# Splitting and quantising weights inside the stages that use them, in a fused attention and FFN kernel

## Chip, cores and metric

One Trainium2 chip, one core. The metric is the device time of one execution in microseconds. The engines are called TensorE (PE, its weight loads PEld), VectorE (DVE), ScalarE (ACT), GpSimd (POOL) and SyncE (SP, which issues every DMA of this kernel).

## What is computed

A block of cross attention and a quantised FFN over x and ctx, both (8, 512, 512) in f32, each part added to its input:

```python
x = x + xattn(layernorm(x), ctx, ctx, Wq, bq, Wk, bk, Wv, bv, Wo, bo)   # 16 heads of 32, RoPE on q and k, causal
x = x + ffn(layernorm(x), w_gate, w_up, w_down)                          # 512 -> 1536 -> 512

def ffn(x, w_gate, w_up, w_down):
    x = act_qdq(x)                                  # 16 bits, one scale for the whole tensor
    up = act_qdq(x @ lpbq_dequant(w_up).T)          # weights: 4 bits, one scale for each block of 32
    gate = act_qdq(x @ lpbq_dequant(w_gate).T)
    gate = act_qdq(gate * fixed_qdq_u16(sigmoid(gate)))
    return act_qdq(gate * up) @ lpbq_dequant(w_down).T
```

A scale over a whole tensor needs that tensor complete; so the FFN goes in stages over all 8 tiles (a tile is one batch row, 512 x 512), and its intermediates go through DRAM.

## The kernel before

Every f32 product is made of f16 parts: an operand is split into a high part (a cast, on ScalarE) and a low part (the rest, on VectorE), and TensorE does three products, high with high, high with low and low with high, so that a 128 x 512 output bank takes 12 matmuls.

Three stages follow each other, each a block of five engine programs, with a barrier between blocks:

- **Weight stage** (`weight_stage`). It loads the four attention weight matrices (`attn_w`), and splits each into `W[m][:, 0]` and `W[m][:, 1]` in SBUF. Then it quantises the gate weights in 6 pairs of 128 x 512 pieces: load, block tops, scale, reciprocal, integers, dequantised values on VectorE; transposes on TensorE through an identity matrix that GpSimd makes (`memset`, `affine_select`); high part on ScalarE, low part on VectorE; store to the DRAM scratch `wf_parts`.
- **Attention** (`attention_stage`). All engines walk one list of steps. `TURN` is that list for one turn, with offsets to the tile a step works on (a tile's work is spread over several turns), and `attention_order` unrolls it from turn -3 on, which leaves out steps of tiles that do not exist; each engine takes its own kinds of step in the order of the list and waits on semaphores for the rest. Step kinds that matter here: `load_x`, `load_c`, `ln` (statistics on VectorE), `rstd` (GpSimd, with `pow`), `norm`, `x` (transposes), `x_high`, `x_low`, `c_high`, `c_low`, `qk` (eight products), `take` (bank to SBUF, ScalarE), `rot`, `mul`, `sum` (RoPE; `mul` on GpSimd), `high`, `low`, `stack` (12 DMAs that lay out parts for the scores), `v`, `v_take`, `scores`, `max`, `exp`, `ex`, `pv`; and at a tile's end `out`, `bias` (GpSimd), `add`, `rstd2` (GpSimd), `nrm2`, `xn2`. The products share two PSUM banks; a bank is free when the take of its last product is done. GpSimd first makes the constants (`memset` and five `affine_select`, L491 to L507), for which TensorE waits. `x` of tile t has its own load; the next may go out when `x` of the last tile is through.
- **FFN** (`ffn_stage`). GpSimd makes its own identity, then does five `partition_all_reduce`, one for each scale. The first, of the tops of x, is needed before anything else: the scale gives the integers of x (`integers`), then high and low parts, then the gate products. The gate weights are read back from `wf_parts`. The gate stage walks 8 tiles x 4 chunks of 3 banks (`N` = 32 chunks, `IC` = 12 pieces a tile), tile after tile; ScalarE evacuates each bank, VectorE takes the top of each chunk (`staged_top`), SP stores it. Beside it the up and down weights are quantised in 12 pairs, every two and a half chunks (`W_AT`, `W_DONE`), by `weights`, `transpose_weights`, `weights_high`, `weights_low`. The up stage and the down stage follow.

The order in the gate stage is written out by hand in each engine's program.

## Time and profile before

| what | value |
|---|---|
| median of 3 runs | 1726.16 us (1724.85 to 1726.25) |
| the profiled execution's own time | 1725.05 us |
| its span | 1723.0 us |
| mean granted TensorE clock | 0.953 |
| TensorE matmul busy | 1499.1 us (87%) |
| VectorE busy | 1266.0 us (73%) |
| ScalarE busy | 904.8 us (53%) |
| GpSimd busy | 213.4 us (12%) |

The span runs from the first to the last instruction. A row of the timeline gives the start, the duration, the engine, the source line, what is written from what, and in brackets how long the engine had been idle and what released it. "issue" as a releaser means that the engine waited for nothing that the profile shows. Source lines are those of the kernel before.

### The profile page before, as it was taken

To read this page: it belongs to the slowest core of one execution; us is meant where nothing else is said; L and a number is where in the kernel's file an instruction comes from. 1 tells how busy PE (TensorE), PEld (TensorE's weight loads), DVE (VectorE), ACT (ScalarE), POOL (GpSimd) and SP (SyncE) were. 2 spreads that over 40 slices of the span, in tenths; PEclk is the share of its full clock that TensorE was granted. 3 is DMA by queue.
4 is the path that set the end of the run, shared out by engine and by line. 5 is a ranking of instruction groups with operands and counts; after the bars stand their busy time and mean duration, and the time that the engine had idled before them with its cause. 6 is when DMAs were issued, how large, how long until landed. Compare 5 with 4: busy or idle time off the path is not lost.

```text
span 1723.0 us, 24280 instructions
## 1 busy us (share of the span) xinstructions
PE 1499.1 (87%) x9104; PEld 718.1 (42%) x9104; DVE 1266.0 (73%) x2329; ACT 904.8 (53%) x1186; POOL 213.4 (12%) x287
## 2 busy tenths in 40 slices
PE   1389999999999999996499999999999700999997
PEld 1134445454545454443144444444444300444443
DVE  6497999999999998885255555389998988444341
ACT  2244555656565655453133333299979987534340
POOL 0232023232323231312100000000000000000000
PEclk9999999999999999998699999999999955999999
DMA  5422323233332332212545453467762489254442
GB/s 183 152 81 69 91 78 98 80 98 92 90 104 88 105 109 55 89 60 84 228 186 205 170 211 150 153 251 293 288 238 104 181 312 364 86 198 150 153 171 92
DMA packets 99525, 257.98 MB, mean 150 GB/s; under 512 B 13392, under 2 KB 38224, under 8 KB 95952
## 3 DMA queue, kind: packets, MB, share of 16 engines
q1 hardware_dynamic: 99408, 256.44, 42.5%
q8 instruction: 72, 1.18, 0.3%
q14 instruction: 45, 0.37, 0.1%
HBM read 142.87 MB, written 88.08 MB: 134 GB/s over the span
## 4 chain that ended last, share of the span: by engine, by line
PE 35%; issue 8%; ACT 5%; DMA 2%; DVE 1%; POOL 0%; SPq 0%; POOLq 0%; ACTq 0%; DVEq 0%
PE f_bank L895 20%; PE f_bank L1521 14%; ACT f_gq L1176 2%; DMA f_raw<-scratch_g_raw 1%; ACT f_stage L1158 1%; ACT f_size L1183 1%; PE f_bank L1487 1%; DMA f_res<-scratch_x 0%; ACT f_sig L1169 0%; DVE f_res L1461 0%; DVE f_gq L1386 0%; DVE f_oi L1444 0%; ACT f_xp L1143 0%; DVE f_peak_u L1329 0%; DVE f_xi L1294 0%
## 5 line engine op out<-in xcount | busy, mean ns | idle before, releaser
L1521 PE MATMUL f_bank<-f_w_up_down,f_op 128*128 128x512 f16 x1152 | 251.3, 382 | 95.0 <-DVE f_op L1454 95.0
L895 PE MATMUL f_bank<-f_xp,f_w_gate 128*128 128x512 f16 x1152 | 253.1, 381 | 20.3 <-DVE f_xp L1298 20.3
L675 DVE CUSTOM_DVE_ANT_0 a_sc<-a_sc,a_causal 128x512 f32<-128x512 f32 (+3 forms) x512 | 239.6, 514 | 41.2 <-PE a_sc L782 39.5
L895 PE MATMUL f_bank<-f_xp,f_w_up_down 128*128 128x512 f16 x1152 | 249.7, 379 | 4.5 <-ACT f_stage L1158 4.5
L599 ACT ACTIVATE a_pt<-a_sct 128x512 f32<-128x512 f32 x320 | 179.8, 592 | 113.2 <-PE a_sct L806 112.6
L1521 PEld LDWEIGHTS f_bank<-f_w_up_down,f_op 128*128 128x128 f16 x1152 | 113.2, 98 | 233.1 <-issue 98.8
L1158 ACT ACTIVATE f_stage<-f_bank 128x512 f32<-128x512 f32 x192 | 107.2, 592 | 179.0 <-PE f_bank L895 174.9
L895 PEld LDWEIGHTS f_bank<-f_xp,f_w_gate 128*128 128x128 f16 x1152 | 113.2, 98 | 155.4 <-issue 23.7
L895 PEld LDWEIGHTS f_bank<-f_xp,f_w_up_down 128*128 128x128 f16 x1152 | 112.3, 98 | 141.7 <-ACT f_stage L1158 5.5
L1329 DVE TENSOR_REDUCE f_peak_g<-f_stage 128x1 f32<-128x1536 f32 x32 | 56.1, 1752 | 111.0 <-ACT f_stage L1158 111.0
L532 POOL TENSOR_TENSOR a_rot<-a_rot,a_sin 128x512 f32<-128x512 f32 x64 | 91.2, 1432 | 364.5 <-DVE a_rot L653 364.5
L782 PE MATMUL a_sc<-a_ks,a_qs 96*128 96x512 f16 (+3 forms) x512 | 122.2, 304 | 10.4 <-DVE a_mx L675 8.1
L804 PE MATMUL a_sct<-a_qs,a_ks 98*128 98x384 f16 (+3 forms) x512 | 127.9, 302 | 0.2 <-ACT a_pt L599 0.2
L746 PE MATMUL a_proj<-Wo,a_aop 128*128 128x512 f16 x384 | 91.8, 392 | 10.7 <-DVE a_aop L702 10.7
L806 PE MATMUL a_sct<-a_mask_t,a_identb 128*128 128x128 bf16 x512 | 95.4, 220 | 0.0
L829 PE MATMUL a_o<-a_pt,a_v 128*32 128x512 f32 (+3 forms) x1024 | 94.7, 441 | 0.2 <-DVE a_rden L690 0.2
L746 PE MATMUL a_proj<-a_cp,Wk 128*128 128x512 f16 x384 | 91.8, 391 | 3.0 <-DVE a_xp L643 3.0
L829 PE MATMUL a_d<-a_pt,a_sel 128*32 128x512 f32 (+3 forms) x1024 | 92.5, 432 | 0.0
L1461 DVE SCALAR_TENSOR_TENSOR f_res<-f_bank,f_scalars,f_res 128x512 f32<-128x512 f32 x32 | 24.0, 749 | 91.9 <-DMA f_res<-scratch_x 81.9
L1169 ACT ACTIVATE f_sig<-f_gq,f_scalars 128x1536 f32<-128x1536 int16 x56 | 87.6, 1573 | 1.5 <-DVE f_sigq L1348 0.5
L746 PE MATMUL a_proj<-Wv,a_cp 128*128 128x512 f16 x384 | 88.3, 383 | 0.0
L746 PE MATMUL a_proj<-a_xp,Wq 128*128 128x512 f16 x384 | 87.8, 379 | 0.0
(160 smaller groups left out, 2263.9 us busy)
## 6 DMA issues: line engine op xcount, KB each, us to landing
f_u<-scratch_u_raw SPq DMA_DIRECT2D x62, 768.0 KB, 6.2
scratch_g_raw<-f_stage SPq DMA_DIRECT2D x32, 768.0 KB, 3.3
f_raw<-scratch_g_raw SPq DMA_DIRECT2D x32, 768.0 KB, 4.6
scratch_u_raw<-f_stage SPq DMA_DIRECT2D x32, 768.0 KB, 3.7
a_ks<-a_qkp SPq DMA_DIRECT2D x192, 64.0 KB, 2.0
a_qs<-a_qkp SPq DMA_DIRECT2D x192, 64.0 KB, 2.0
a_xt<-in_x SPq DMA_DIRECT2D x8, 1024.0 KB, 5.9
a_ct<-in_ctxT SPq DMA_DIRECT2D x8, 1024.0 KB, 6.1
```

Of the source, the lines that this page charges most:

```text
L532: pool.tensor_tensor(rot[:, i % 2], rot[:, i % 2], sin[:], ALU.mult).then_inc(s_mul, 1)
L599: act.activation(pt[:, EXP_UNITS[e]], sct[(at(s_tfull, "exp", t, g, e) - 1) % 2][:], ACT.Exp, scale=EXP_SCALE).then_inc(s_exp, 1)
L675: last = dve.tensor_tensor_reduce(bank[:, col:col + w], bank[:, col:col + w], causal[:, S - w:], 1.0, LOWEST, ALU.add, ALU.max, accum_out= ...
L746: last = pe.matmul(bank[:], left(a, c), right(z, c), start=n == 0, stop=n == 3 * C - 1)
L782: last = pe.matmul(bank[:, col:col + w], qs[0:KROWS, at_ring, j, sbt * P:w], ks[0:KROWS, at_ring, j, 0:w], start=True, stop=True)
L804: pe.matmul(bank[:, col:col + w], ks[0:MROWS, at_ring, j, tb * P:(tb + 1) * P], qs[0:MROWS, at_ring, j, tb * P:S], start=True, stop=False)
L806: last = pe.matmul(bank[:, col:col + P], identb[:], mask_t[:], start=False, stop=True)
L829: last = pe.matmul(dst[j * D:(j + 1) * D, tb * P:S], left, pt[:, u, col:col + w], start=tb == 0 and (dst is ps_o or g == 0), stop=tb == 2 ...
L895: last = pe.matmul(bank, left(a, c), right(z, c), start=n == 0, stop=n == 3 * chunks - 1)
L1158: act.activation(stage[n % 2][:, j], bank[:, r % RING], ACT.Copy).then_inc(s_evac, 1)
L1169: act.activation(sig[k % 2][:], gq[:, g // CH, g % CH], ACT.Sigmoid, scale=table[:, G_S:G_S + 1]).then_inc(s_sig, 1)
L1521: last = pe.matmul(bank[:, (i * ST + st) % 8].rearrange("p (r n) -> p r n", r=C), op[:, c, a, j, cols], w_down[:, rows_of, z, ic % C, :], ...
```

## The change

- The weight stage is gone. The four attention weight matrices are loaded and split inside attention: `w_load` (into space that `pt`, `att` and `v[1]` use later), `w_high`, `w_low`, in a hand-written list `OPENING` of steps of the first turn, ahead of the unrolled turns. Products and takes wait for the split they need. In `OPENING` the statistics of tile 1 (`ln`, 1) stand after the V split, and the O split stands last.
- The gate weights are quantised inside the gate stage: 18 pairs pass through it (`PAIRS`) instead of 12, the first six for the gate (`GATE_PAIRS`), straight into `w`; `wf_parts` is gone. The first eight chunks alternate between tiles 0 and 1 (`GATE_CHUNKS`), so that each weight piece serves two tiles when it comes. VectorE does the first pair ahead of the integers of tiles 0 and 1.
- One identity matrix, made in attention, serves both stages; the FFN's GpSimd program is five all-reduces.
- GpSimd does one more `partition_all_reduce` in attention, after `rstd2` of tile 6, on two unused columns of `power`, whose result nobody reads.

```diff
-def weight_stage(nc, wf, attn_w, wf_parts, W):
...
+
...
+    ("w_load", 0, 3), ("ln", 0), ("rstd", 0), ("c_high", 0), ("c_low", 0), ("w_high", 0, 0), ("w_low", 0, 0),
+    ("norm", 0), ("x", 0, 0), ("x_high", 0, 0), ("x_low", 0, 0), ("x", 0, 1), ("x_high", 0, 1), ("x_low", 0, 1),
+    ("x", 0, 2), ("x_high", 0, 2), ("x_low", 0, 2), ("x", 0, 3), ("x_high", 0, 3), ("x_low", 0, 3), ("load_x", 1),
+    ("w_high", 0, 1), ("w_low", 0, 1), ("qk", 0, 0), ("qk", 0, 1), ("qk", 0, 2), ("qk", 0, 3), ("take", 0, 0),
+    ("rot", 0, 0), ("mul", 0, 0), ("take", 0, 1), ("rot", 0, 1), ("mul", 0, 1), ("sum", 0, 0), ("high", 0, 0),
+    ("take", 0, 2), ("low", 0, 0), ("sum", 0, 1), ("rot", 0, 2), ("mul", 0, 2), ("high", 0, 1), ("low", 0, 1),
+    ("w_high", 0, 2), ("w_low", 0, 2), ("ln", 1), ("rstd", 1), ("stack", 0, 0), ("take", 0, 3), ("sum", 0, 2),
+    ("rot", 0, 3), ("mul", 0, 3), ("high", 0, 2), ("low", 0, 2), ("sum", 0, 3), ("high", 0, 3), ("low", 0, 3),
+    ("stack", 0, 1), ("w_high", 0, 3), ("w_low", 0, 3),
+)
+
+
 def attention_order():
...
+
+def attention_stage(nc, x, ctxT, attn_w, biases, rope, x1, xn2T, peak, ident):
 
...
+
...
+                    elif kind == "w_load":
+                        m = arg[0]
+                        sp.dma_start(raw[SPLITS[m]], attn_w["qkvo".index(SPLITS[m])]).then_inc(s_win[m], 16)
+                    elif kind == "tables":
+                        for dst, src in ((b_q, biases[0]), (b_k, biases[1]), (b_v, biases[2]), (b_o, biases[3]),
+                                         (cos, rope[0]), (sin, rope[1])):
+                            sp.dma_start(dst[:], src).then_inc(s_w, 16)
...
                         pool.tensor_tensor(shift2[:, 1, one], shift2[:, 0, one], rstd2[:, one], ALU.mult).then_inc(s_rstd2, 1)
+                        if (t, st) == (B - 2, ST - 1):
+                            after(pool, s_rstd, "rstd", B - 1)
+                            pool.partition_all_reduce(power[:, 1:2], power[:, 2:3], P, bass.bass_isa.ReduceOp.max).then_inc(s_const, 1)
...
+                    if kind == "w_high":
+                        m = SPLITS[arg[0]]
+                        act.wait_ge(s_win[arg[0]], 16)
+                        act.activation(W[m][:, 0], raw[m], ACT.Copy, scale=W_UP).then_inc(s_whi, 1)
...
                         after(act, s_pv, "pv", t, g, 2)
                         after(act, s_aolo, "ao_low", t - 1, g)
+                        after(act, s_wlo, "w_low", 0, SPLITS.index("v"))
                         act.activation(att[:, g], ps_o[:], ACT.Copy).then_inc(s_pvread, 1)
...
+                    elif kind == "w_low":
+                        m = SPLITS[arg[0]]
+                        after(dve, s_whi, "w_high", t, *arg)
+                        dve.scalar_tensor_tensor(W[m][:, 1], raw[m], W_UP, W[m][:, 0], ALU.mult,
+                                                 ALU.subtract).then_inc(s_wlo, 1)
...
+                        after(pe, s_wlo, "w_low", 0, SPLITS.index(m))
...
                     elif kind == "v":
                         cols = slice(arg[0] * P, (arg[0] + 1) * P)
+                        after(pe, s_wlo, "w_low", 0, SPLITS.index("v"))
                         product(next_bank("v", t, *arg), lambda a, c: cp[:, a, c, cols], lambda z, c: W["v"][:, z, c])
...
-W_AT = tuple(5 * q // 2 for q in range(IC))
-W_DONE = tuple(at + 2 for at in W_AT)
...
+FIRST_BANKS = ((0, 0), (0, 1), (1, 0), (1, 1), (0, 2), (1, 2))
+GATE_BANKS = FIRST_BANKS + tuple((n, j) for n in range(2, N) for j in range(PIECES))
+EVACUATED = tuple(max(r for r, (m, _) in enumerate(GATE_BANKS) if m == n) + 1 for n in range(N))
+TILE_DONE = tuple(max(r for r, (n, _) in enumerate(GATE_BANKS) if GATE_CHUNKS[n][0] == t) + 1 for t in range(T))
+
...
+W_AT = (0, 0, 0, 1, 2, 3) + tuple(6 + 2 * q for q in range(PAIRS - GATE_PAIRS))
+W_DONE = (0, 3, 5, 8, 11, 15) + tuple(3 * at + 5 for at in W_AT[GATE_PAIRS:])
+LOW_AT = (0, 0, 1, 2, 3, 5) + tuple(at + 1 for at in W_AT[GATE_PAIRS:])
+
...
+INT_LOW_AT = (0, 0, 7, 8) + tuple(4 * (t - 1) + 1 for t in range(4, T))
+HIGH_AT = (0, 0, TILE_DONE[0], TILE_DONE[1]) + tuple(PIECES * n for n in INT_LOW_AT[4:])
+XN_AT = (0, 0, 0, 0) + tuple(n + 1 for n in INT_AT[2:T - 2])
 
...
+                load_weights(0)
                 load_xn(0)
-                for c in range(CH):
-                    pieces = slice(c * PIECES, (c + 1) * PIECES)
-                    sp.dma_start(w[:, pieces].rearrange("p k a c n -> p k (a c n)"),
-                                 wf_parts[pieces].rearrange("k p a n -> p k (a n)")).then_inc(s_w[c], 16)
                 load_xn(1)
-                for q in range(3):
-                    load_weights(q)
+                load_weights(1)
+                load_weights(2)
+                load_xn(2)
+                load_weights(3)
+                load_xn(3)
                 store_x(0)
+                store_x(1)
+                load_weights(4)
                 for n in range(N):
-                    t, c = n // CH, n % CH
+                    t, c = GATE_CHUNKS[n]
                     store_chunk(n, g_raw[t, c])
-                    if c == 0 and t + 2 < T:
-                        load_xn(t + 2)
-                    if c == 1 and t + 1 < T - 2:
-                        store_x(t + 1)
...
+                    if n >= 2 * CH and c == 0 and t < T - 2:
+                        store_x(t)
+                    for q in range(5, PAIRS):
+                        if n == W_AT[q - 3]:
                             load_weights(q)
...
             def _(pool):
-                pool.memset(ident[:], 0.0).then_inc(s_id, 1)
-                pool.wait_ge(s_id, 1)
-                pool.affine_select(out=ident[:], in_=ident[:], compare_op=ALU.not_equal, fill=1.0, base=0,
-                                   pattern=[[-1, P]], channel_multiplier=1).then_inc(s_id, 1)
                 for n, col in enumerate((X_MAX, G_MAX, F_MAX, U_MAX, O_MAX)):
                     pool.wait_ge(s_ready, n + 1)
                     pool.partition_all_reduce(table[:, col:col + 1], table[:, TOP:TOP + 1], P, RMAX).then_inc(s_max, 1)
+
...
                 def weights_high(q):
                     act.wait_ge(s_wt, q + 1)
                     for k in range(2):
-                        act.activation(w_next[:, 2 * q + k, 0].rearrange("p c n -> p (c n)"), wbank[:, k],
+                        act.activation(weights_of(q, k)[:, 0].rearrange("p c n -> p (c n)"), wbank[:, k],
                                        ACT.Copy, scale=W_UP).then_inc(s_whi, 1)
...
                 high(0)
-                for n in range(N):
-                    if n % CH == 1 and n // CH + 1 < T:
-                        high(n // CH + 1)
-                    if n in W_DONE:
-                        weights_high(W_DONE.index(n))
-                    evacuate(n)
+                weights_high(0)
+                high(1)
+                for r, (n, j) in enumerate(GATE_BANKS):
+                    if r in HIGH_AT[2:]:
+                        high(HIGH_AT.index(r, 2))
+                    if r in W_DONE[1:]:
+                        weights_high(W_DONE.index(r))
+                    evacuate(r, n, j)
...
+                    dve.wait_ge(s_evac, EVACUATED[n] if n < N else PIECES * (n + 1))
...
+                weight_scales(0)
+                weights(0)
                 integers(0)
+                integers(1)
+                weights_low(0)
+                integers_low(0)
+                integers_low(1)
+                weight_scales(1)
+                weights(1)
                 for n in range(N):
-                    if n % CH == 1 and n // CH + 1 < T:
-                        integers(n // CH + 1)
-                    if n in W_AT:
-                        weights(W_AT.index(n))
-                    if n in W_DONE:
-                        weights_low(W_DONE.index(n))
+                    here = W_AT.index(n, 2) if n in W_AT[2:] else None
+                    if here is not None:
+                        weight_scales(here)
+                    if n in LOW_AT[1:]:
+                        weights_low(LOW_AT.index(n, 1))
+                    if here is not None:
+                        weights(here)
+                    if n in INT_AT[2:]:
+                        integers(INT_AT.index(n, 2))
+                    if n in INT_LOW_AT[2:]:
+                        integers_low(INT_LOW_AT.index(n, 2))
                     staged_top(n, peak_g)
...
-                for t in range(T):
-                    pe.wait_ge(s_lo, t + 1)
-                    for ic in range(IC):
-                        n = t * CH + ic // PIECES
-                        if ic % PIECES == 0 and n in W_DONE:
-                            transpose_weights(W_DONE.index(n))
-                        if t == 0 and ic % PIECES == 0:
-                            pe.wait_ge(s_w[ic // PIECES], 16)
-                        projection(t * IC + ic, w, ic, t % 2)
-
-                pe.wait_ge(s_wlo, 2 * IC)
+                for r, (n, j) in enumerate(GATE_BANKS):
+                    t, c = GATE_CHUNKS[n]
+                    ic = c * PIECES + j
+                    if r in W_DONE:
+                        transpose_weights(W_DONE.index(r))
+                    if t < 2:
+                        pe.wait_ge(s_wlo, 2 * (ic // 2 + 1))
+                    if ic == 0:
+                        pe.wait_ge(s_lo, t + 1)
+                    projection(r, w, ic, t % 2)
+
+                pe.wait_ge(s_wlo, 2 * PAIRS)
...
-
-            W = [until_ffn.enter_context(nc.sbuf_tensor("W" + m, [P, 2, C, E], F16)) for m in "qkvo"]
-            weight_stage(nc, wf[0:IC].rearrange("(n k) p c -> n k p c", k=2), attn_w,
-                         wf_parts.rearrange("(n k) p a c -> n k p a c", k=2), W)
-            attention_stage(nc, x, ctxT, W, [b_qkv[0], b_qkv[1], b_qkv[2], b_o], rope, x1, xn2T, peak_x)
...
+        peak_x, ident = sb("peak_x", [P, ST], F32), sb("ident", [P, P], F32)
+        attention_stage(nc, x, ctxT, attn_w, [b_qkv[0], b_qkv[1], b_qkv[2], b_o], rope, x1, xn2T, peak_x, ident)
+        ffn_stage(nc, wf, xn2T, x_int, g_raw, u_raw, w_down, x1, out, peak_x, ident)
```

## Rows read from the trace of the kernel before

**Rows 1.** stretches: busy us (count) of five engines, granted clock, DMA share, GB/s

```profile
150.00:700.00 550.00, 548.76 (x4301) 275.24 (x4300) 513.25 (x1387) 315.08 (x554) 148.48 (x174) 1.00 0.30 89
...
832.00:851.00 19.00, 0.00 (x0) 0.00 (x0) 2.80 (x6) 1.91 (x1) 0.87 (x3) 0.50 0.84 322
```

**Rows 2.** timeline of the start: start us, us, engine, line, out<-in, [idle <-releaser]

```profile
0.74 12.43 SPq L122 DMA_DIRECT2D w_aw<-in_attn_w  x4
5.63 1.91 ACT L147 ACTIVATE Wq<-w_aw 128x2048 f16<-128x2048 f32 x1 [3.62 <-DMA w_aw<-in_attn_w]
7.57 2.29 DVE L165 SCALAR_TENSOR_TENSOR Wq<-w_aw,Wq 128x2048 f16<-128x2048 f32 x1 [7.57 <-ACT Wq L147]
8.58 1.91 ACT L147 ACTIVATE Wk<-w_aw 128x2048 f16<-128x2048 f32 x1 [1.04 <-DMA w_aw<-in_attn_w]
...
11.87 1.09 POOL L140 TENSOR_SCALAR_AFFINE_SELECT w_ident<-w_ident 128x128 f32<-128x128 f32 x1 [10.94 <-issue]
```

**Rows 3.** timeline of the opening of attention

```profile
59.55 0.10 POOL L491 MEMSET a_power<- 128x4 f32 x1 [46.59 <-POOLq L108]
59.57 0.39 SPq L447 DMA_DIRECT2D a_xt<-in_x  x1
...
67.71 0.26 POOL L514 TENSOR_SCALAR a_rstd<-a_mv 128x4 f32<-128x4 f32 x1 [5.39 <-DVE a_mv L635]
...
69.77 2.93 ACT L559 ACTIVATE a_xt<-a_xt,a_shift,a_rstd 128x512 f32<-128x512 f32 x4 [14.71 <-POOL a_shift L519]
...
72.84 1.94 PE L756 MATMUL a_proj<-a_ident,a_xt 128*128 128x128 f32 x8 [18.93 <-ACT a_xt L559]
...
80.28 7.52 PE L746 MATMUL a_proj<-a_cp,Wk 128*128 128x512 f16 x24 [2.98 <-DVE a_xp L643]
...
82.48 2.47 DVE L632 BATCH_NORM_STATS2 a_stats<-a_xt 128x6 f32<-128x512 f32 x4 [1.75 <-DMA a_xt<-in_x]
...
94.28 7.81 SPq L464 DMA_DIRECT2D a_ks<-a_qkp  x12
...
102.19 7.62 SPq L464 DMA_DIRECT2D a_qs<-a_qkp  x12
...
111.42 0.59 PE L782 MATMUL a_sc<-a_ks,a_qs 96*128 96x512 f16 x3 [0.31 <-DMA a_qs<-a_qkp]
```

**Rows 4.** timeline of the last turn of attention, GpSimd and VectorE

```profile
789.89 0.19 POOL L546 TENSOR_TENSOR a_shift<-a_shift,a_rstd 128x1 f32<-128x1 f32 x1
797.58 2.60 POOL L536 TENSOR_TENSOR a_res<-a_res,a_bo 128x512 f32<-128x512 f32 x2 [7.50 <-DMA a_res<-in_x]
...
811.63 0.69 DVE L708 SCALAR_TENSOR_TENSOR a_res<-a_proj,a_res 128x512 f32<-128x512 f32 x1 [5.39 <-PE a_proj L746]
```

**Rows 5.** timeline of the entry to the FFN

```profile
835.01 0.29 POOL L1130 TENSOR_SCALAR_AFFINE_SELECT f_ident<-f_ident 128x128 f32<-128x128 f32 x1
...
845.87 0.38 POOL L1134 PARTITION_ALL_REDUCE f_scalars<-f_scalars  x1 [10.56 <-issue]
...
851.44 18.01 PE L895 MATMUL f_bank<-f_xp,f_w_gate 128*128 128x512 f16 x72 [20.28 <-DVE f_xp L1298]
```

**Rows 6.** chain of waits in the gate stage: start us, us, what

```profile
869.45 0.87 PE f_bank L1487 x8
870.32 15.54 PE f_bank L895 x72
```

**Rows 7.** one weight pair on VectorE, timeline

```profile
852.37 1.22 DVE L1306 TENSOR_REDUCE f_wtop<-f_wraw 128x32 f32<-128x1024 f32 x1 [1.03 <-DMA f_wraw<-in_wf]
...
855.48 1.23 DVE L1317 TENSOR_TENSOR f_wdeq<-f_wint,f_wtop 128x1024 f32<-128x1024 int16 x1
```

**Rows 8.** groups by line, 850 to 1114 us: busy us, mean ns | idle before

```profile
L1329 DVE TENSOR_REDUCE f_peak_g<-f_stage 128x1 f32<-128x1536 f32 x32 | 56.1, 1752 | 111.0 <-ACT f_stage L1158 111.0
L1324 DVE SCALAR_TENSOR_TENSOR f_w_up_down<-f_bank,f_w_up_down 128x512 f16<-128x512 f32 x24 | 15.4, 681 | 0.0
...
L1148 ACT ACTIVATE f_w_up_down<-f_bank 128x512 f16<-128x512 f32 x24 | 13.0, 592 | 2.8 <-PE f_bank L1487 2.8
```

214 lines of the change are left out of this document (48 added, 166 removed).

## The prediction

> **What bounds the kernel now.** I read the stretches of the span first, then the timeline at the places that the change touches. Between 150 and 700 us TensorE is busy for 548.8 of 550 us and VectorE for 513 [rows 1]; in the gate stage the banks of matmuls stand end to end, with only weight transposes between them [rows 6]. The change goes inside the second of these, and shifts both. What it can shorten is the time in which TensorE does almost nothing: the weight stage ahead of attention (whose first load goes out at 59.57 us [rows 3]), the ramp from there to the first scores at 111.42 [rows 3], and the hole between attention and gate stage, 832 to 851 us, with no matmul and the granted clock at 0.50, the 1.2 GHz level [rows 1]. Everything behind the first scores and behind the first gate matmul keeps its order, so a shift there travels to the end undiminished. The sum is made against the profiled execution: span 1723.0, time 1725.05 us; the median of the three runs, 1726.16, lies 1.1 above it.
>
> **The opening: what goes.** The weight stage goes: attention starts 58.8 us earlier (59.57 less the 0.74 of the first load [rows 2, 3]). But its four splits of the attention weights come back inside attention, each 1.91 us on ScalarE and 2.29 on VectorE [rows 2]. The loads ahead (x, context, four weights of 1 MB each) land after 4.9 us for the first and 2.9 more for each further one, as ScalarE's starts at 5.63 and 8.58 show [rows 2]; so x and context are there by 9 us, the K weights by 12.
>
> **The opening: what comes first now.** GpSimd. Its first affine_select starts at 11.87 us after 10.94 us of idle without a releaser ("issue") [rows 2]; this looks like fetching code, and it stays, for the selects of attention become the first ones. Attention's constants took from 59.55 to 62.32, where the idle 5.39 ahead of 67.71 begins [rows 3]: now 0.7 + 2.8 + 10.9 + 0.8 (a first select lasts 1.09 instead of 0.29 [rows 2, 5]) = 15.2 us. Then statistics and normalisation, 5.1 us from 67.71 to the first transpose at 72.84 [rows 3]. One thing isn't seen: in those 5.39 us GpSimd waited for VectorE, and a second fetch, for the arithmetic, can hide there. It costs between 0 and 5.4 in the new order; I take 1.8, nearer the bottom, since nothing later in that stage shows a gap without releaser. First transpose at 22.1. From there to the first Q/K product it was 7.4 us, with the context split in between [rows 3]; without it four rounds of TensorE 1.0, ScalarE 0.6, VectorE 0.7 [rows 3, 8], overlapped in two banks, come to 4.9. The first product starts at 27.0 instead of 80.28: 53.3 saved there.
>
> **The opening: what is put in behind it.** From the first product to the first scores it was 31.1 us: RoPE on VectorE, then two queues of 12 stacking loads on SP, 7.8 and 7.6 us [rows 3]. The K split hides under GpSimd's constants, the Q split under the first product. The V split (2.3 on VectorE) and the next tile's statistics (2.5 and 0.3 [rows 3]), which lay under the first product before, now stand between the second and third RoPE piece: +5.1 on the way to the second stack. The O split stands on ScalarE ahead of the take of product 4, with the normalisation of tile 1 (2.9 [rows 3]) behind it, before takes 5 to 7, which free the banks of the last Q/K and V products, which TensorE has ahead of the first scores. That is 1.9 + 2.3 + 2.9 = 7.1, and I count 6.1 of it on the path, the second stack covering the rest. TensorE stands idle there for 8 us, and a bank of 12 matmuls takes 2.5 us more at the low level (72 matmuls took 18.01 us at the start of the gate stage, 15.54 later [rows 6, 5]): +2.5; and 0.8 for the changed order of takes and high parts. Sum 14.5. First scores at 72.6 instead of 111.42: **38.8 saved**. Bounds: 54 if nothing of it comes through, 31 if the unseen fetch is 5.4 and three banks are slow.
>
> **The tail of attention.** One all-reduce is put on GpSimd behind the statistics of tile 6, which end at 790.1 [rows 4]. Before the first all-reduce of today there are 10.56 us of idle without releaser, though a select had just run [rows 5]. So the fetch of 10.94 at the start did not serve the all-reduce; it looks as if what is resident holds one set of operations. No row shows the way back from all-reduce to arithmetic: it costs between 0 and 10.9, and I take 10.9, the length of the two fetches seen. Queued behind it on GpSimd are the bias additions of the last tile, and VectorE's add waits for them: 790.1 + 10.6 + 0.4 + 10.9 = 812.0, plus 1.3 for a bias = 813.3, where VectorE's add began at 811.63 [rows 4]. The 7.5 us in which GpSimd waited for a load there [rows 4] are the cover; it is gone, and 1.7 stick out. The next bias is ready 1.3 later, the next product 2.6 later, so by the second add the delay is 0.8, and that remains: **+0.8** (0 to 1.7).
>
> **The entry to the gate stage.** If the way back puts the all-reduce out, its fetch is paid again here; only the identity (0.5) and a little ahead of it are gone: -0.8. After the all-reduce came 5.2 us to the first matmul (scalars, integers, high part, low part) [rows 5]. Now VectorE does the first weight pair ahead of the integers, 852.37 to 856.71 = 4.3 us; ScalarE's two high parts (2 x 0.59) stand ahead of the low parts (2 x 0.68), and these ahead of the tile's low part [rows 7, 8]: 4.3 + 1.1 + 1.3 - 0.8 = **+5.9**. The transposes hide under the integers of two tiles and the high part. The raw weights, half a megabyte ahead of x in SP's queue, land in the shadow of the fetch; without the fetch they and x would be late by 2 to 3 us.
>
> **Inside the gate stage.** Eighteen pairs instead of twelve pass through it. Each is a gap of 0.87 us in the row of banks [rows 6]; the first now lies before the first matmul, so 5 x 0.87 = **+4.4**. VectorE must keep up: 4.3 + 1.4 for a pair and 1.75 for the top of a chunk [rows 7, 8] are 7.5 of the 8.6 us that three banks and a pair of transposes last. With tiles 0 and 1 side by side a pair serves four banks, and counting the first fifteen banks by these durations I find each pair's low parts ready before its bank is up: no stall. If this cover goes, a bank waits 2 us. Later one pair falls on two chunks.
>
> **Sum.** -38.8 + 0.8 + 5.9 + 4.4 = -27.7: 1725.05 - 27.7 = 1697.3, as a median (+1.1) 1698.4.
>
> On these fetches the Trainium skill says (GPSIMD Engine Reference, section 2.1, Instruction dispatch) that the first call into a freshly loaded kernel library costs about 6 us, with no instruction in the profile. By that figure entry and opening would each cost some 4.7 less and the tail nothing, an estimate of 1688; the gaps of 10.94 and 10.56 of this trace are longer, and the sum goes by them.
>
> **Rivals.**
> - *The all-reduce stays resident* through the bias additions. For it: within attention GpSimd passes from selects to arithmetic without a visible gap. Against: the gap ahead of the all-reduce comes straight after a select [rows 5]. Then the entry has no fetch, 10.56 less, of which 2.6 come back as waiting for the loads, and the tail costs nothing: 1698.4 - 7.9 - 0.8 = 1690. Chance 0.13.
> - *The splits hide*: stacks and idle engines swallow most of the 14.5 us, only 3 stay: 1687. Chance 0.1.
> - *The opening pays more*: the unseen fetch is 5.4 instead of 1.8, and two more banks run at the low level (+5): 1707. Chance 0.2.
> - *Slower than before*: in the opening of the gate stage TensorE stops at each pair for transposes, high parts and low parts in turn, and its clock stays at the low level while tiles 0 and 1 run side by side. A bank then takes 5.1 instead of 2.6 us; 11 of the 24 banks eat the gain of 27.7, all 24 add 61: 1759. Against it: the first three banks run without a stop in my count, and before, the second bank ran at full speed. Chance 0.03.
> - *It doesn't do what it says*: the start moves, but another bound keeps the first scores near 111: 1736. Chance 0.01.
>
> **Numbers.** Forecast 1698.4, chance 0.53. The range takes in the first three rivals and the bounds of the fetches: 1684 to 1709. A change of 0.2%, 3.5 us, is about what a measurement can tell. Faster by more: 0.95; within: 0.01; slower: 0.04.
>
> **What would show it.** A first select near 13 us, first transpose near 22, first product at 27, first scores at 70 to 75. At the end of attention an all-reduce after one long gap and the bias after a second. At the entry a gap of over 10 us before the all-reduce (gone, if the first rival holds), the first gate matmul 6 us later in its stage than before, then banks without a break. The prediction is wrong if scores start before 65 or after 80, or if TensorE's gate row has holes.

## The result and the profile after

The changed kernel takes 1696.96 us (median of 4 runs, 1694.99 to 1697.84), beside 1725.51 us for the kernel before (4 runs); the ratio is 0.9841, with an interval of 0.983 to 0.9853. The forecast was 1698.4 us, in a range of 1684 to 1709. The profiled execution of the changed kernel took 1694.99 us, with a span of 1693.1 (before: 1723.0) and a mean granted clock of 0.947.

Source lines in this part are those of the changed kernel, unless another is named. "..." stands for left-out rows.

**Five marks cut the span.** The first scores matmul; the first operation of VectorE in the FFN; the first gate matmul; the first up matmul; the first down matmul. The table gives the first mark and then the distance to each next one, in us, for the two kernels and for every experiment below. Each mark is the start of one row of the timeline.

| kernel | first scores | to FFN | to gate | to up | to down | span |
|---|---|---|---|---|---|---|
| before | 111.42 | 723.28 | 16.74 | 261.42 | 349.19 | 1723.0 |
| after | 71.48 | 722.61 | 20.13 | 269.82 | 349.46 | 1693.1 |
| no_early_reduce | 70.01 | 724.07 | 20.49 | 270.35 | 349.80 | 1694.7 |
| late_reduce | 70.61 | 723.00 | 14.42 | 269.19 | 349.71 | 1687.8 |
| low_part_first | 71.72 | 724.74 | 19.61 | 264.91 | 348.73 | 1689.6 |
| quiet_fetch | 74.77 | 722.71 | 20.74 | 269.50 | 349.89 | 1698.6 |
| gate_part_alone | 78.71 | 719.30 | 20.60 | 269.62 | 349.60 | 1699.0 |
| attention_part_alone | 108.44 | 724.64 | 16.33 | 260.43 | 349.82 | 1719.4 |
| x_first | 71.05 | 724.39 | 20.33 | 270.35 | 348.68 | 1695.4 |
| statistics_before_selects | 69.25 | 721.68 | 20.50 | 270.23 | 348.84 | 1690.6 |
| o_split_later | 68.08 | 724.27 | 21.18 | 269.94 | 349.79 | 1692.8 |
| weights_behind_fetch | 71.32 | 722.32 | 20.34 | 269.97 | 348.64 | 1692.8 |
| one_tile_at_a_time | 70.52 | 721.72 | 20.43 | 297.10 | 349.68 | 1719.7 |
| together | 68.25 | 721.24 | 15.50 | 265.58 | 349.62 | 1680.0 |

The table also shows how far a mark wanders by itself. Five kernels have the opening of the changed kernel unaltered (after, no_early_reduce, late_reduce, low_part_first, one_tile_at_a_time): their first scores lie between 70.01 and 71.72, their way to the FFN between 721.72 and 724.74. The gate stage wanders least: where its code is that of the changed kernel, 269.2 to 270.4. So a difference says something from 1.2 us on in the gate stage, from 1.7 at the first scores, and from 3 in attention. The way from the first product to the first scores lies between 42.85 and 44.37 in these five.

**The opening.** It gains 39.94 us. The timeline of the changed kernel has the rows that answer to [rows 2, 3]:

```profile
6.37 2.47 DVE L519 BATCH_NORM_STATS2 a_stats<-a_xt 128x6 f32<-128x512 f32 x4 [5.52 <-DMA a_xt<-in_x]
8.77 0.36 DVE L522 BATCH_NORM_AGGREGATE a_mv<-a_stats 128x2 f32<-128x6 f32 x4
...
13.43 2.34 POOL L378 TENSOR_SCALAR_AFFINE_SELECT ident<-ident 128x128 f32<-128x128 f32 x1 [11.16 <-issue]
...
16.87 0.26 POOL L390 TENSOR_SCALAR a_rstd<-a_mv 128x4 f32<-128x4 f32 x1
...
21.99 1.94 PE L648 MATMUL a_proj<-ident,a_xt 128*128 128x128 f32 x8 [21.99 <-ACT a_xt L442]
...
27.11 6.82 PE L638 MATMUL a_proj<-a_cp,a_Wk 128*128 128x512 f16 x24 [0.65 <-DVE a_xp L535]
...
42.86 2.29 DVE L526 SCALAR_TENSOR_TENSOR a_Wv<-a_att,a_Wv 128x2048 f16<-128x2048 f32 x1 [1.11 <-ACT a_Wv L433]
...
45.21 5.30 PE L638 MATMUL a_proj<-a_Wv,a_cp 128*128 128x512 f16 x12 [3.50 <-DVE a_Wv L526]
...
56.27 5.01 PE L638 MATMUL a_proj<-a_cp,a_Wk 128*128 128x512 f16 x12 [5.76 <-ACT a_tmp L457]
...
71.48 0.60 PE L676 MATMUL a_sc<-a_ks,a_qs 96*128 96x512 f16 x3
```

The reader is to see two things. GpSimd comes to its first select only after 11.16 us, and its arithmetic (L390) follows the selects without a gap, though VectorE had the statistics ready at 9.1 (L522). And behind the first product TensorE waits twice for the splits that now stand there, once for V and once for ScalarE, where the O split is 1.9 of the 5.76 us; each time the bank behind the wait takes 5 us here instead of the 2.75 of a bank at the full clock. The stretches of that time (the column ahead of the last two is the granted clock) show it falling from 1.00 to 0.69 and 0.67:

```profile
30.00:40.00 10.00, 10.00 (x47) 4.45 (x46) 6.70 (x13) 2.58 (x4) 2.88 (x2) 1.00 0.10 39
40.00:50.00 10.00, 6.50 (x20) 2.23 (x18) 8.77 (x18) 3.64 (x4) 3.72 (x4) 0.69 0.26 67
50.00:60.00 10.00, 4.24 (x11) 1.34 (x10) 5.43 (x7) 6.30 (x8) 3.57 (x4) 0.67 0.23 59
```

**The end of attention and the entry** [rows 4, 5]. GpSimd and VectorE:

```profile
754.38 0.38 POOL L425 PARTITION_ALL_REDUCE a_power<-a_power  x1 [5.80 <-issue]
762.15 3.31 POOL L412 TENSOR_TENSOR a_res<-a_res,a_bo 128x512 f32<-128x512 f32 x2 [7.40 <-issue]
...
802.18 0.38 POOL L1043 PARTITION_ALL_REDUCE f_scalars<-f_scalars  x1 [13.72 <-issue]
```

```profile
794.09 0.16 DVE L1197 TENSOR_REDUCE f_scalars<-peak_x 128x1 f32<-128x4 f32 x1 [3.87 <-PEq L312]
802.59 0.15 DVE L830 TENSOR_SCALAR f_scalars<-f_scalars 128x1 f32<-128x1 f32 x1 [8.34 <-POOL f_scalars L1043]
```

Three gaps without a releaser: ahead of the added all-reduce, ahead of the first arithmetic behind it, and again ahead of the all-reduce that the FFN needs. The added one did not keep its code resident: VectorE still waits 8.34 us.

**The gate stage** is 8.40 us longer. Of that 4.35 are the five more weight transposes (17 instead of 12 lie between the first gate and the first up matmul, 0.87 each as in [rows 6]). The rest is one hole, which the chain of waits shows, with start, duration and what was waited for:

```profile
880.55 0.89 PE f_bank L1420 x8
...
881.46 1.09 ACT f_w_up_down L1061 x2
...
882.58 0.04 DVE f_w_up_down L1246
...
883.87 0.85 DVE f_xi L1209
...
884.98 1.23 DVE f_xp L1215
...
886.25 3.87 PE f_bank L806 x10
```

Tile 2 is to start here. TensorE transposes a weight pair, ScalarE makes its high part, and VectorE, which has sat idle, makes the pair's low part first, then integers of tile 3, and only then the low part of tile 2, for which TensorE waits.

### The profile page after: what moved, and what is told of

Read it like the earlier page. It is cut to its first block, busy times and chain, and to the rows that moved or that the text cites. A ratio compares the mean times of both kernels' runs of the same rounds, so it can differ in the third digit from the quotient of the medians.

```text
span 1693.1 us, 24224 instructions
## 1 busy us (share of the span) xinstructions
PE 1498.7 (89%) x9104; PEld 715.6 (42%) x9104; DVE 1264.9 (75%) x2335; ACT 905.8 (53%) x1192; POOL 215.2 (13%) x284
## 4 chain that ended last, share of the span: by engine, by line
PE 40%; issue 7%; ACT 4%; DVE 1%; DMA 0%; SPq 0%; POOL 0%; POOLq 0%; ACTq 0%; DVEq 0%
PE f_bank L806 24%; PE f_bank L1455 14%; ACT f_gq L1089 2%; ACT f_stage L1069 1%; PE f_bank L1420 1%; ACT f_size L1096 1%; DMA f_res<-scratch_x 0%; ACT f_sig L1082 0%; DVE f_res L1396 0%; DVE f_gq L1321 0%; DVE f_xp L1215 0%; DVE f_oi L1379 0%; DVE f_xi L1209 0%; ACT f_xp L1056 0%; DVE f_peak_u L1251 0%
## 5 line engine op out<-in xcount | busy, mean ns | idle before, releaser
L567 DVE CUSTOM_DVE_ANT_0 a_sc<-a_sc,a_causal 128x512 f32<-128x512 f32 (+3 forms) x512 | 239.6, 514 | 40.5 <-PE a_sc L676 38.8
L638 PE MATMUL a_proj<-a_Wo,a_aop 128*128 128x512 f16 x384 | 91.2, 390 | 12.0 <-DVE a_aop L594 12.0
L638 PE MATMUL a_proj<-a_cp,a_Wk 128*128 128x512 f16 x384 | 92.2, 392 | 6.4 <-ACT a_tmp L457 5.8
L638 PE MATMUL a_proj<-a_Wv,a_cp 128*128 128x512 f16 x384 | 91.9, 395 | 3.5 <-DVE a_Wv L526 3.5
L638 PE MATMUL a_proj<-a_xp,a_Wq 128*128 128x512 f16 x384 | 87.8, 379 | 0.0
```

Source lines behind the costliest of these rows:

```text
L567: last = dve.tensor_tensor_reduce(bank[:, col:col + w], bank[:, col:col + w], causal[:, S - w:], 1.0, LOWEST, ALU.add, ALU.max, accum_out= ...
L638: last = pe.matmul(bank[:], left(a, c), right(z, c), start=n == 0, stop=n == 3 * C - 1)
```

## Experiments

**Was the added all-reduce worth anything?** Its result is used by nobody, so it can go.

```
-                        if (t, st) == (B - 2, ST - 1):
-                            after(pool, s_rstd, "rstd", B - 1)
-                            pool.partition_all_reduce(power[:, 1:2], power[:, 2:3], P, bass.bass_isa.ReduceOp.max).then_inc(s_const, 1)
```

> The changed kernel without the all-reduce added at the end of attention. Theory: that all-reduce costs nothing and brings nothing. In the changed kernel GpSimd shows a gap of 5.80 us ahead of it and 7.40 behind it, both under work that the end of attention does not wait for, and the fetch is paid once more at the entry to the FFN. So without it: the last turn's first bias addition goes back to about 6 us after the last statistics, the first add of the last tile stays 700 us behind the first scores, the entry (first FFN instruction of VectorE to first gate matmul) stays at 20.1 us within 1, time the same within 1 us. Rival: the early fetch makes the one at the entry cheaper (8.1 us now against 10.56 in the kernel before). Then the entry grows by 2.5 us to 22.6 and so does the time.

Measured: 1696.51 us in one run. The entry takes 20.49 us (20.13 with it). For the cost in attention I take the way from the last statistics of tile 6 on GpSimd (the row that answers to the first of [rows 4], at 748.39 and at 748.29) to the first FFN operation: 45.70 with the all-reduce, 45.79 without. As far as one run can tell, it neither helps nor costs. In this kernel the bias additions wait for their load until 756.74, with it they start at 762.15; the 5.4 us lie on an engine with room.

**The same all-reduce, one tile later**, behind the last arithmetic that GpSimd does in attention:

```
-                        if (t, st) == (B - 2, ST - 1):
+                        if (t, st) == (B - 1, ST - 1):
```

> The changed kernel with the added all-reduce moved to the very last GpSimd work of attention (behind the statistics of the last tile instead of the last but one). Theory: the code of the all-reduce stays resident only as long as no arithmetic follows, and its fetch can lie under the last stores and the barrier. The fetch starts at 788.5 us and ends near 795, and the all-reduce of the FFN then runs at once, near 795 instead of 802. The raw weights and x, issued at 794, become what is late: x at about 801. First gate matmul 4 us earlier than in the changed kernel (about 810), time 4 us less, about 1693 as a median. Rival 1: the barrier waits for GpSimd's fetch, and the gain is under 1 us. Rival 2: a fetch is paid at every block's first all-reduce anyway: no gain at all, the gap at the entry stays at about 8 us.

Measured: 1689.59 us, ratio to before 0.9796 (0.9779 to 0.9812). GpSimd:

```profile
792.87 0.38 POOL L425 PARTITION_ALL_REDUCE a_power<-a_power  x1 [6.38 <-issue]
793.87 0.35 POOL L1043 PARTITION_ALL_REDUCE f_scalars<-f_scalars  x1 [0.62 <-DVE f_scalars L1197]
```

The second all-reduce starts without a gap. The entry falls from 20.13 to 14.42 us. What became late next is the raw weights: VectorE waits 2.18 us for their load. And the block of attention ends 1.4 later (47.12 from the last statistics of tile 6 to the FFN, instead of 45.70), since its end now waits for the all-reduce. From those statistics to the first gate matmul it is 61.54 instead of 65.83: -4.3. The medians lie 7.4 apart, of which these marks show 4.3 and the spans 5.3; the rest is not traced to a place. So the mechanism of my first rival (the all-reduce stays resident) exists. In the changed kernel GpSimd does only arithmetic between the two all-reduces, so that is what put the code out, as far as these two kernels can tell.

**The hole ahead of tile 2.**

```
+                    if n == INT_LOW_AT[2]:
+                        integers_low(2)
                     if here is not None:
                         weight_scales(here)
...
-                    if n in INT_LOW_AT[2:]:
-                        integers_low(INT_LOW_AT.index(n, 2))
+                    if n in INT_LOW_AT[3:]:
+                        integers_low(INT_LOW_AT.index(n, 3))
```

> The changed kernel with one step of VectorE moved in the gate stage: the low part of tile 2 ahead of the low parts of the seventh weight pair and the integers of tile 3, all in chunk 7. Theory: in the changed kernel TensorE stands for 2.2 us before tile 2 (idle until VectorE's low part), because VectorE waits for the seventh pair's transposes and high parts first, and then runs a bank at the low clock level (3.8 us of waiting on ScalarE for the next bank instead of 2.0). With the step moved the hole is gone: gate stage 265.8 instead of 269.8 us, time 4.1 us less. Rival: only the idle 2.2 us goes, the slow bank has another cause: -2.2 us. Rival 2: the hole moves to the transposes of the next pair or to tile 3: no change.

Measured: 1692.01 us, ratio 0.9814 (0.9797 to 0.983). VectorE and TensorE of this kernel:

```profile
878.87 1.22 DVE L1215 TENSOR_TENSOR f_xp<-f_xi,f_xp 128x2048 f16<-128x2048 int16 x1
```

```profile
882.30 15.70 PE L806 MATMUL f_bank<-f_xp,f_w_gate 128*128 128x512 f16 x72
```

The low part is ready at 880.1, the six banks run through, and the gate stage takes 264.91 us: 4.9 less than 269.82. Only 4.1 of this is the hole. From the start of the pair of transposes ahead of it (880.39, here 881.43) to the first up matmul it is 203.65 us in the changed kernel and 199.55 here; the other 0.8 lies in the first three banks, 10.08 and 9.27 us, which the edit does not touch. Of the 4.1 the idle time was 2.24, and the slow bank behind it about 1.8 (ScalarE waits 3.81 us for it, and 1.91 to 1.99 for the next ones). That is the second part of the extra 8.40, to 0.1.

The opening of this kernel, whose code is that of the changed one, shows one thing more, its first two banks behind a wait:

```profile
45.48 2.76 PE L638 MATMUL a_proj<-a_Wv,a_cp 128*128 128x512 f16 x12 [3.50 <-DVE a_Wv L526]
56.54 4.98 PE L638 MATMUL a_proj<-a_cp,a_Wk 128*128 128x512 f16 x12 [8.29 <-ACT a_tmp L457]
```

V's bank runs at the full clock here, behind the same wait of 3.50 us, and TensorE waits 2.5 us longer for the next one. So V's slow bank in the changed kernel lies wholly under that next wait.

**What makes GpSimd's gaps long?** SyncE holds back its loads, at the start until GpSimd has run its first select, and at the FFN until the all-reduce is done:

```
+                sp.wait_ge(s_const, 12)
                 for kind, t, *arg in steps:
                     if kind == "load_x":
...
+                sp.wait_ge(s_max, 1)
                 load_weights(0)
                 load_xn(0)
```

> The changed kernel with SP holding its first loads of attention until GpSimd has made its first identity matrix, and its first loads of the FFN until the first all-reduce is done. So both fetches at these places run with no other transfer. Theory: the fetch takes 5.8 us when the DMA engines are quiet, as at the end of attention, and 8 to 11 when the big loads run beside it (11.16 and 8.1 in the changed kernel, 10.94 and 10.56 in the kernel before). So here: gap ahead of the first select about 6 us instead of 11.16, gap from the start of the FFN to its all-reduce about 6 instead of 8.1. Rival: the fetch at the very start of the program is long for a reason of its own, or depends on the code and not on the traffic: 11 and 8 stay. The time says nothing here (the loads come late: up to 10 us slower).

Measured: 1700.39 us in one run. GpSimd at the start, then VectorE at the entry:

```profile
9.53 0.28 POOL L379 TENSOR_SCALAR_AFFINE_SELECT ident<-ident 128x128 f32<-128x128 f32 x1 [7.26 <-issue]
```

```profile
803.85 0.15 DVE L831 TENSOR_SCALAR f_scalars<-f_scalars 128x1 f32<-128x1 f32 x1 [6.21 <-POOL f_scalars L1045]
...
807.17 1.22 DVE L1227 TENSOR_REDUCE f_wtop<-f_wraw 128x32 f32<-128x1024 f32 x1 [2.77 <-DMA f_wraw<-in_wf]
```

The stretches give the load of the DMA engines (the last column but one) beside the gaps, first of the changed kernel, then of this one:

```profile
2.30:13.40 11.10, 0.00 (x0) 0.00 (x0) 5.12 (x10) 3.82 (x2) 0.00 (x0) 1.00 0.97 382
748.60:754.40 5.80, 4.07 (x58) 2.21 (x56) 2.91 (x1) 2.73 (x5) 0.02 (x1) 1.00 0.13 46
...
794.10:802.20 8.10, 0.00 (x0) 0.00 (x0) 0.15 (x1) 0.00 (x0) 0.02 (x1) 0.50 0.84 330
```

```profile
2.30:9.50 7.20, 0.00 (x0) 0.00 (x0) 0.00 (x0) 0.00 (x0) 0.00 (x0) 1.00 0.00 0
797.50:803.40 5.90, 0.00 (x0) 0.00 (x0) 0.14 (x1) 0.00 (x0) 0.00 (x0) 0.50 0.00 0
```

Without a load beside it the gap at the start is 7.26 instead of 11.16, so 3.9 us go. The first select takes 0.28 instead of 2.34, but the 2 us come back in a later operation, once the loads run (the shift at 19.90 takes 2.08). At the entry the way from the first FFN operation to the all-reduce is 6.0 instead of 8.1, where the other kernels with this entry have 7.6 to 9.1. The traffic lengthens the gap at both places; that the gap is a fetch of code is what I take it for, no row names it. The loads that were held back cost more: the first scores come 3.3 us later and the entry is 0.6 longer.

**Can the opening have both?** Two forms. In the first only x goes out ahead of the wait; in the second x and the context, and ScalarE normalises tile 0 before it splits K.

```
                         sp.dma_start(xt[:], x[t].rearrange("(s p) e -> p s e", p=P)).then_inc(s_x, 16)
+                        if t == 0:
+                            sp.wait_ge(s_const, 12)
```

```
-    ("w_load", 0, 3), ("ln", 0), ("rstd", 0), ("c_high", 0), ("c_low", 0), ("w_high", 0, 0), ("w_low", 0, 0),
-    ("norm", 0), ("x", 0, 0), ("x_high", 0, 0), ("x_low", 0, 0), ("x", 0, 1), ("x_high", 0, 1), ("x_low", 0, 1),
+    ("w_load", 0, 3), ("ln", 0), ("rstd", 0), ("c_high", 0), ("c_low", 0), ("norm", 0), ("w_high", 0, 0),
+    ("w_low", 0, 0), ("x", 0, 0), ("x_high", 0, 0), ("x_low", 0, 0), ("x", 0, 1), ("x_high", 0, 1), ("x_low", 0, 1),
...
                     elif kind == "w_load":
                         m = arg[0]
+                        if m == 0:
+                            sp.wait_ge(s_const, 12)
```

> The changed kernel; SyncE sends the first tile of x at once, then waits until GpSimd has run its first select before it sends the other loads of the opening. Theory (GpSimd's long gap at the start is the fetch of its code, made longer by the loads beside it: 7.3 us with no load beside it, 11.2 with all): the first select starts at 9.5 to 11 us instead of 13.4, the statistics no longer wait, the first product starts at 24.5 to 25.5 instead of 27.1 and the first scores come 1 to 2.5 us earlier; the K weights, 8 us later than now, become the late input. Rival (the later loads cost more than GpSimd gives): first scores at 72 or later.

> The changed kernel; SyncE sends x and the context at once and holds the four weight loads and the tables until GpSimd's first select has run, and ScalarE normalises tile 0 ahead of the K split instead of behind it. Theory (the fetch of GpSimd's code is made longer only by loads that are in flight beside it, and with x and context alone it stays near 7.4 to 9 us): first select at 9.7 to 11.5 us, normalisation from 13 to 14.5, K weights landed at 16 to 17, first product at 22.5 to 24.5 instead of 27.1, first scores at 67.5 to 69.5, about 1694. Rival (any load beside it gives the full 11 us): first select at 13, then the K weights land at 19, first product at 27 or later and nothing gained.

Measured: x_first 1696.95 us, ratio 0.9851 (0.9835 to 0.9868); weights_behind_fetch 1695.71 us, ratio 0.9839 (0.9819 to 0.9858). GpSimd does what was expected, with a gap of 7.40 us (DMA share 0.38 beside it) and 10.05 (share 0.56), and its statistics end at 13.1 and 16.0 instead of 18.9. But the first product starts at 27.76 and 26.35 instead of 27.11, and the first scores at 71.05 and 71.32. ScalarE of x_first shows why:

```profile
15.31 1.91 ACT L440 ACTIVATE a_cp<-a_ct 128x2048 f16<-128x2048 f32 x1 [13.31 <-DMA a_ct<-in_ctxT]
17.76 1.91 ACT L435 ACTIVATE a_Wk<-a_pt 128x2048 f16<-128x2048 f32 x1 [0.54 <-DMA a_pt<-in_attn_w]
19.58 2.92 ACT L444 ACTIVATE a_xt<-a_xt,a_shift,a_rstd 128x512 f32<-128x512 f32 x4
```

The context and K come late, and the normalisation stands behind their splits. With the normalisation first, K's split stands in the midst of the transposes. My theory for both, that the first scores gain 1 to 4 us, falls; that the gap follows the traffic stands.

**GpSimd's order**: statistics of tile 0 ahead of the five selects.

```
-                for t in (ident, ident16, identb):
-                    pool.affine_select(out=t[:], in_=t[:], compare_op=ALU.not_equal, fill=1.0, base=0,
-                                       pattern=[[-1, P]], channel_multiplier=1).then_inc(s_const, 1)
...
                     if kind == "rstd":
...
                         if t == 0:
+                            for t in (ident, ident16, identb):
+                                pool.affine_select(out=t[:], in_=t[:], compare_op=ALU.not_equal, fill=1.0, base=0,
+                                                   pattern=[[-1, P]], channel_multiplier=1).then_inc(s_const, 1)
...
+                            pool.wait_ge(s_const, 16)
```

> The changed kernel; GpSimd computes the first tile's deviation and shift ahead of the five selects, which are needed only by the first transpose. Theory (GpSimd is the last thing that the first transpose waits for): normalisation on ScalarE starts 1 to 3 us earlier (at 16 to 18 instead of 18.9), the first transpose at 19 to 21 instead of 22.0, first scores 1 to 3 us earlier, 1694 to 1696. Rival (the arithmetic needs a fetch of its own, and the selects then another): normalisation at 17 but the first transpose at 25 or later, slower by 3 us or more.

Measured: 1692.6 us, ratio 0.9833 (0.9816 to 0.9849). The first transpose starts at 20.71 instead of 21.99, the first product at 25.83, where the five kernels with the old order have 27.11 to 27.43: 1.3 us are gained up to there. The first scores come at 69.25, 0.8 below the lowest of the five, less than that mark wanders; the interval of the ratio overlaps that of the changed kernel. GpSimd's first operation has a gap of the same size, 11.86, and lasts 1.73 us, though it is now arithmetic: the gap and the long operation do not belong to the select.

**The O split behind the first scores.**

```
-    ("stack", 0, 1), ("w_high", 0, 3), ("w_low", 0, 3),
+    ("stack", 0, 1),
...
-    return [*OPENING, *(step for step in turns if step not in OPENING)]
+    steps = [*OPENING, *(step for step in turns if step not in OPENING)]
+    here = steps.index(("mp", 0, 0))
+    return [*steps[:here], ("w_high", 0, 3), ("w_low", 0, 3), *steps[here:]]
```

> The changed kernel with one move: the O weights are split on ScalarE and VectorE behind the first ten maxima (ahead of the step mp of pair 0) instead of at the end of the opening. Theory (the O split and the normalisation behind it hold up the takes and so the products that TensorE must finish before the first scores): first scores 2 to 5 us earlier than 71.5, at 66.5 to 69.5; the 4.2 us of the split land on ScalarE and VectorE beside scores, so that at most 2.3 us come back before the FFN; about 1694. Rival (the second stack sets the first scores): first scores within 1 us of 71.5.

Measured: 1694.04 us, ratio 0.9823 (0.9801 to 0.9845). First scores at 68.08, 40.86 us after the first product instead of 44.37, or of 42.85 to 44.37 in the five kernels of the old order: the O split cost 2.0 to 3.5 there. From there to the FFN it is 724.27, within the spread of the others, so what comes back can't be told; the FFN starts at 792.35, where the five kernels of the old order lie between 792.24 and 796.46. A gain at the end of the kernel is not shown by this run.

**The two halves of the change, each alone.** Both edits are shown against the kernel before, by the call of the weight stage. In the first that stage only splits the attention weights, attention and its order are those of before, and the gate stage and the shared identity those of the changed kernel:

```
-            weight_stage(nc, wf[0:IC].rearrange("(n k) p c -> n k p c", k=2), attn_w,
-                         wf_parts.rearrange("(n k) p a c -> n k p a c", k=2), W)
+            weight_stage(nc, attn_w, W)
```

In the second the weight stage only quantises the gate weights, attention is that of the changed kernel without the added all-reduce, and the FFN is that of before:

```
+        weight_stage(nc, wf[0:IC].rearrange("(n k) p c -> n k p c", k=2),
+                     wf_parts.rearrange("(n k) p a c -> n k p a c", k=2))
```

> Only the gate part of the change: the weight stage ahead of attention stays but only splits the four attention weights; attention is that of before; the gate weights are quantised in the gate stage, two tiles side by side, with one shared identity. Theory (most of the opening's gain is the quantisation of the gate weights that leaves the opening, not the attention split that enters the first turn): the weight stage ends near 22 us instead of 59.5, attention needs its 51.9 us from first load to first scores, so first scores at 74 to 75; entry and gate stage cost what they cost in the changed kernel (first FFN operation to first gate matmul about 17.5, since no second all-reduce is added: GpSimd fetches once, about 10.5 from the last statistics; gate stage 269.8). About 1697 us. Rival (the attention split inside the first turn is needed for half of the gain): first scores above 85, 1708 or more.

> Only the attention part: the weight stage quantises the gate weights alone, and the attention weights are split inside the first turn; no added all-reduce; FFN of before. Theory (in the weight stage the attention splits lie on ScalarE and VectorE ahead of the gate pairs and cost some 14 us; inside attention they cost the same again in another place): weight stage ends at 44 to 47 instead of 59.5, attention needs 65 to 69 us to its first scores instead of 51.9, so first scores at 109 to 114, and the time is that of before, 1722 to 1728. Rival (inside attention the splits are mostly hidden): first scores below 105, 1719 or less.

Measured: gate part 1702.8 us, ratio 0.9888 (0.9871 to 0.9904); attention part 1720.47 us, ratio 0.9984 (0.9973 to 0.9995). First scores 32.7 and 3.0 us earlier than before; both together 39.9. Most of the gain is indeed the quantisation leaving the opening. The gate part was expected at 1697 us, with first scores at 74 to 75 and an entry of 17.5; its entry takes 20.60, 3.1 more, since from GpSimd's last statistics to its all-reduce it is 14.1 us and not the 10.5 expected. Its first scores came 4 us behind what I expected, and its timeline shows where:

```profile
33.88 0.28 POOL L401 TENSOR_SCALAR_AFFINE_SELECT ident<-ident 128x128 f32<-128x128 f32 x1 [10.79 <-issue]
```

Its first load for attention goes out at 21.55; from there to the first scores it is 57.2 us, where it was 51.9 before [rows 3]. The short weight stage has no work for GpSimd, and the fetch falls behind the barrier. In the changed kernel it runs beside the loads and the K split. The 4.2 us by which the whole change exceeds the sum of its halves are of the size of this (57.2 less 51.9 is 5.3). The attention part was expected at 1722 to 1728 us with first scores at 109 to 114; both came a little lower (1720.47 and 108.44), and its rival (the splits are hidden, below 105) did not come.

**Are the two tiles side by side needed?** The gate stage takes tile 0 through its twelve banks, then tile 1; its weights are quantised there all the same; the steps of ScalarE and VectorE are moved to suit (not shown).

```
-GATE_CHUNKS = tuple((k % 2, k // 2) for k in range(2 * CH)) + tuple((n // CH, n % CH) for n in range(2 * CH, N))
-FIRST_BANKS = ((0, 0), (0, 1), (1, 0), (1, 1), (0, 2), (1, 2))
+GATE_CHUNKS = tuple((n // CH, n % CH) for n in range(N))
+FIRST_BANKS = tuple((n, j) for n in range(2) for j in range(PIECES))
...
-W_DONE = (0, 3, 5, 8, 11, 15) + tuple(3 * at + 5 for at in W_AT[GATE_PAIRS:])
+W_DONE = (0, 2, 4, 6, 8, 10) + tuple(3 * at + 5 for at in W_AT[GATE_PAIRS:])
...
```

> The changed kernel, but the gate stage takes tile 0 through all its banks and then tile 1, as before, with the gate weights still quantised in it: a pair of weights now serves two banks (5.2 us of TensorE) instead of four. Theory (VectorE needs 5.7 us for a pair and 1.75 for the top of each chunk of three banks, so some 6.9 us for what TensorE does in 5.2 plus 0.9 of transposes): TensorE stops at the pairs, 1 to 2 us each over five pairs, and the gate stage is 5 to 12 us longer than the 269.8 of the changed kernel; 1702 to 1709. Rival (the first tile is carried by the buffers and nothing stops): within 3 us of the changed kernel. Second rival (the holes keep TensorE's clock at its low level): over 1715.

Measured: 1723.81 us, ratio 1.0002 (0.9993 to 1.0012): the whole gain of the change is gone. The gate stage takes 297.10 us, 27.3 more. TensorE:

```profile
820.45 1.04 PE L1422 MATMUL f_bank<-ident,f_wdeq 128*128 128x128 f32 x8
823.99 7.04 PE L806 MATMUL f_bank<-f_xp,f_w_gate 128*128 128x512 f16 x24 [2.50 <-DVE f_w_gate L1246]
830.87 1.04 PE L1422 MATMUL f_bank<-ident,f_wdeq 128*128 128x128 f32 x8
834.40 7.04 PE L806 MATMUL f_bank<-f_xp,f_w_gate 128*128 128x512 f16 x24 [2.50 <-DVE f_w_gate L1246]
...
846.79 7.96 PE L806 MATMUL f_bank<-f_xp,f_w_gate 128*128 128x512 f16 x24 [4.47 <-DVE f_w_gate L1246]
...
869.30 1.97 PE L1422 MATMUL f_bank<-ident,f_wdeq 128*128 128x128 f32 x8 [4.13 <-DVE f_wdeq L1239]
```

and its stretches:

```profile
805.00:850.00 45.00, 29.82 (x112) 13.89 (x113) 30.30 (x35) 11.52 (x16) 0.00 (x0) 0.73 0.48 175
850.00:900.00 50.00, 40.87 (x166) 18.26 (x165) 16.27 (x16) 11.13 (x17) 0.00 (x0) 0.84 0.22 79
900.00:950.00 50.00, 50.00 (x246) 24.19 (x244) 29.71 (x30) 16.40 (x26) 0.00 (x0) 1.00 0.54 195
```

The second of the recorded rivals came, over 1715. It is not mainly the rate of VectorE, as I had it: it is busy for 30.3 of 45 us. Each pair is transposed directly ahead of the banks that use it, so TensorE waits for a high part (1.1) and a low part (1.2), 2.50 us, and the two banks behind it take 7.04 instead of the 5.34 of two banks at the full clock; the granted clock is 0.73 in this stretch. Two waits are longer because VectorE comes late: 4.47 us at the third pair (846.79), and 4.13 ahead of the transposes of the fifth (869.30). From the first gate matmul to the start of the eleventh bank, at 873.77, it is 61.1 us; ten banks at 2.59 and five transposes at 0.87 are 30.3, the waits 18.6, and some 12 are left for the low clock. What this run does not tell is whether tile after tile would do with the transposes further ahead of their use; that wasn't tried.

**Together**: the four moves that stood up or might (late_reduce, low_part_first, statistics_before_selects, o_split_later), in one kernel.

> The changed kernel with the four moves that each gained alone: the added all-reduce behind the last statistics of attention, the low part of gate tile 2 ahead of the chunk's weight and integer work, GpSimd's first statistics ahead of its selects, and the O split behind the first ten maxima. Theory (the four holes lie behind one another and are independent): against the changed kernel's 1697, -5 to -7.5 at the entry, -3.5 to -4.1 in the gate stage, -2 to -3 at the first scores from the statistics and -3.4 there from the O split, of which 1.7 come back before the FFN: first scores at 65 to 67, first gate matmul at 802 to 804, 1681 to 1685. Rival (the earlier start is spent again inside attention, where VectorE has no room): first scores as early, but first gate matmul at 806 or later, 1687 or more.

Measured, as expected: 1683.0 us (1681.7 to 1684.23), ratio 0.977 (0.9756 to 0.9783), against 0.9841 for the changed kernel: 0.7% less, some 12 us; the spans differ by 13.1. First scores at 68.25, not the 65 to 67 expected: with the statistics earlier and O later it is no earlier than with O later alone. From the first product it is 42.36 us here and 40.86 there, a difference that this way also shows between kernels with the same code, so whether the two moves add can't be told. The FFN starts at 789.49, 2.75 before the earliest of the five with the old opening. The first gate matmul starts at 804.99 (802 to 804 expected). Entry 15.50 and gate stage 265.58, 1.1 and 0.7 more than with each move alone.

## Why the prediction was right

The forecast was off by 1.4 us, less than its parts were: some of them were wrong and made up for each other, and that is luck. Against the profiled execution, for which the sum was made (1697.3 against 1694.99), the opening gave 1.1 us more than predicted, attention 1.5, the entry 2.5, and the stages behind the gate stage 1.1, while the gate stage took 4.0 more. One of the prediction's own signs of being wrong did come: the gate row has a hole. By its own steps:

- **First scores, -38.8 predicted, -39.9 measured.** The marks on the way lie within 0.2 up to the first product: first transpose 22.1 (21.99), first product 27.0 (27.11). One term under them was wrong in kind. I took 1.8 us for an unseen fetch for the arithmetic, between 0 and 5.4. There is none: the statistics follow the last select at 16.87. In its place the first select took 2.34 instead of the 1.09 that I carried over from [rows 2], and the gap was 11.16 instead of 10.9. The sum came out right since both stand in the same queue.
- **Behind the first product, 14.5 predicted, 13.2 measured** (44.37 less the 31.14 from [rows 3]); 13.1 in attention_part_alone, 11.7 to 13.2 in the five kernels with this opening. The O split's term of 6.1 was too large: moving it away gave 2.0 to 3.5. The term of one slow bank, 2.5, was of the right size, though two banks run at the low level, V's at 45.21 (5.30) and the one at 56.27 (5.01). V's costs nothing, as low_part_first shows, where it runs at the full clock and the first scores come 44.29 us after the first product, 44.37 here. The V split with the statistics (5.1) wasn't separated.
- **The tail, +0.8 predicted.** By the way from tile 6's last statistics to the FFN, 44.81 before and 45.70 after, I would be right to the decimal; but without the all-reduce it is 45.79. The all-reduce and its way back cost nothing, and where the 0.9 comes from is open (attention_part_alone, with the same attention and the FFN of before, has 44.85; gate_part_alone, with the attention of before, has 43.70, so a difference of 1 us says little here). Its own working gave 0.4 and not 0.8 for the second add: a bias ready at 814.6, a product at 814.2. The step that failed is the size of the two fetches: 5.80 and at most 7.40 us, not 10.6 and 10.9. I took both lengths from gaps with heavy loads beside them and put them where the DMA engines are at 0.13 and 0.29.
- **The entry, +5.9 predicted, +3.4 measured**, 2.9 to 4.4 over all kernels with this entry. The work behind the all-reduce was counted rightly: from its end to the first matmul it is 11.7 us instead of 5.2, so +6.5. What was missed is the way to it: 8.1 us from VectorE's first FFN operation to the all-reduce, where it was 11.2 (845.87 [rows 5] less 834.70), so -3.1, of which I had given 0.8 for the identity. The gap was forecast at over 10 us and is 8.1, beside a DMA share of 0.84; before, it was 10.56 beside 0.95.
- **The gate stage, +4.4 predicted, +8.4 measured.** Five transposes at 0.87 were right. "No stall" was wrong: I had counted VectorE's order against the banks for the first fifteen banks, and the hole stands ahead of the twenty-fifth, where tile 2 begins and the side-by-side ends. It is an error of the count's length, not of a duration; low_part_first takes it out, 4.1 us.
- **The slower rival** (low clock through the first banks of the gate stage, 1759) did not come, but one_tile_at_a_time shows that its mechanism is near: stops of 2.5 to 4.5 us at the pairs, with the clock held down, cost 27 us. With the transposes where they stand, the change pays only with the two tiles side by side.
- **The first rival** (all-reduce resident, 1690) failed as the change is written, and holds one tile later, at 1689.59. That the times agree so well is chance, since the hole of the gate stage and 1.4 us at the end of attention are in the measured one and not in the rival; of its terms the 2.6 us that I had given back at the loads came out as 2.2.
- **The two rivals on the opening** both fail. "The splits hide" (3 of 14.5 us stay): 13.2 stay. "The opening pays more": the unseen fetch isn't there, and the one bank more that is slow costs nothing. Two sums of the prediction are a little off and change nothing: with that fetch and two more slow banks 30.2 us are saved and not 31, and first scores near 111 would give 1737 and not 1736.

**The length of GpSimd's gaps.** On these the Trainium skill says (GPSIMD Engine Reference, section 2.1, Instruction dispatch) that the first call to a freshly loaded kernel of GpSimd's costs about 6 us and isn't seen as an instruction. The trace agrees where the DMA engines have little to do: 5.80 to 6.38 us ahead of an all-reduce in the kernels here, at DMA shares of 0.00 to 0.21. It does not at the start, where the gap is 7.26 us even with no load beside it. The estimate by that figure, 1688, is further off than the sum: at both places where it took 6 us the loads run, and the gaps are 11.16 and 8.1 us. That these are the same fetch, made longer by the loads, fits quiet_fetch.

## What to carry to other kernels

A duration without a visible cause is a price under the conditions in which it was read: before putting it elsewhere, look at what ran beside it, here the DMA share. A by-hand schedule has to be counted up to where its pattern changes (the end of the side-by-side, the first tile behind it), not until it looks steady. And an early call that is to keep code resident belongs behind the last operation of another kind: ahead of it the added all-reduce gave nothing, behind it 5.7 us at the entry, of which 1.4 went at the end of attention.

## What the runs showed of the hardware

- The gap ahead of GpSimd's first operation of a kind grows with the DMA share beside it: ahead of the first select 7.26 us at a share of 0.00, 7.40 at 0.38, 9.22 at 0.45 (attention_part_alone), 10.05 at 0.56, 10.94 at 0.60 (before) and 11.16 at 0.97; ahead of an all-reduce 5.96 at 0.00, 5.80 at 0.13, 8.1 at 0.84 and 10.56 at 0.95 (before). In most kernels one operation at the gap's end or shortly behind it takes 1.4 to 2.1 us longer than its like, and needn't be of a certain kind: 2.34 for the first select here, 2.34 for the third in o_split_later, 2.08 for the shift in quiet_fetch, once the loads ran.
- Between selects and arithmetic there is no such gap (the last select ends at 16.8, the arithmetic starts at 16.87); between arithmetic and an all-reduce there is one each way, 5.80 us ahead of it and at most 7.40 behind it.
- TensorE can pay twice for a wait: with idle times of 2.24 and 2.50 us the next bank or two also ran below the full clock, 1.7 us more for two banks in one_tile_at_a_time. Taking the hole of 2.24 out gained 4.1. It isn't so each time: behind the wait of 3.50 for V the bank took 5.30 us here and 2.76, the time at the full clock, in low_part_first and attention_part_alone.
